# A transformer layer on eight cores: a second PSUM bank for P·V, and a new order of copies on ScalarE

**Profiler page.** How to read it: one execution, slowest core, us unless ns; L and a number is a source line. 1 busy time by engine, 2 the same in 40 slices (tenths; PEclk the granted TensorE clock), 3 DMA queues, 4 the chain that set the end, 5 groups by cost and what they waited for, 6 DMA issues and landing times.

```text
span 85.0 us, 1383 instructions; the slowest of 8 cores (83.7 to 85.0 us)
## 1 busy us (share of the span) xinstructions
PE 73.2 (86%) x482; PEld 55.6 (65%) x482; DVE 69.2 (81%) x164; ACT 52.5 (62%) x91; POOL 35.6 (42%) x48
## 2 busy tenths in 40 slices
PE   3991789999979999999998979999999999999300
PEld 1340779999879657675555457746888889999200
DVE  4654982979989899898999886789999979972990
ACT  6022555219999999999889458945991329208130
POOL 7960169420776458193596492000896000000000
PEclk9999999999999999999999999999999999999995
DMA  0969989999999999999700000000000000000003
GB/s 18 252 89 323 337 267 358 324 343 347 332 351 297 368 367 350 329 333 350 273 11 0 0 0 0 8 0 0 0 0 0 0 0 0 0 0 8 0 0 123
DMA packets 2742, 13.08 MB, mean 154 GB/s; under 512 B 304, under 2 KB 816, under 8 KB 1712
## 3 DMA queue, kind: packets, MB, share of 16 engines
q1 hardware_dynamic: 2592, 12.86, 47.4%
q10 hardware_dynamic: 144, 0.13, 0.5%
HBM read 12.73 MB, written 0.26 MB: 153 GB/s over the span
## 4 chain that ended last, share of the span: by engine, by line
PE 62%; DVE 18%; DMA 7%; ACT 6%; issue 3%; SPq 1%; DVEq 0%
PE ps L1059 18%; DMA x<-x 7%; PE ps L816 7%; PE ps L943 6%; PE ps L909 5%; PE ps L1075 5%; PE ps L967 5%; PE ps L989 4%; PE ps L811 3%; PE ps L859 3%; ACT probs L490 2%; PE ps L1018 2%; DVE kT L618 2%; DVE rope_sum L602 1%; PE ps L977 1%
## 5 line engine op out<-in xcount | busy, mean ns | idle before, releaser
L377 POOL TENSOR_TENSOR gul<-gu_raw,guh 128x256 fp32r<-128x256 f32 x24 | 19.9, 857 | 13.9 <-ACT guh L423 8.7
L490 ACT ACTIVATE probs<-ps 128x384 f32<-128x384 f32 (+1 forms) x24 | 11.5, 533 | 0.9 <-PE ps L943 0.2
L943 PE MATMUL ps<-qT,kT 128*128 128x256 f32 (+2 forms) x32 | 10.3, 385 | 0.0
L909 PE MATMUL ps<-kT,qT 128*128 128x512 f32 (+2 forms) x24 | 8.7, 387 | 0.8 <-ACT qT L437 0.7
L386 POOL TENSOR_TENSOR wdl<-wd_raw,wdh 128x256 fp32r<-128x256 f32 x4 | 5.4, 1371 | 8.4 <-DVE gate_scale L743 8.4
L859 PE MATMUL ps<-warm 128*128 128x512 bf16 x23 | 7.1, 459 | 1.3 <-POOL warm L338 1.3
L647 DVE TENSOR_REDUCE mx<-ps 128x1 f32<-128x384 f32 (+2 forms) x14 | 7.3, 552 | 0.7 <-PE ps L921 0.7
L394 ACT ACTIVATE sd<-mv,epsc 128x1 f32<-128x1 f32 x8 | 2.2, 291 | 7.5 <-DVE mv L564 7.5
L1059 PE MATMUL ps<-gul,x2h 128*128 128x512 f32 (+1 forms) x24 | 6.9, 368 | 0.0
L653 DVE CUSTOM_DVE_ANT_0 ps<-ps,mask_wide 128x512 f32<-128x512 f32 (+1 forms) x10 | 6.4, 690 | 0.2 <-PE ps L909 0.2
L423 ACT ACTIVATE guh<-gu_raw 128x1024 fp32r<-128x1024 f32 x6 | 6.4, 1069 | 0.0
(11 more groups left out here) (127 smaller groups left out, 189.0 us busy)
## 6 DMA issues: line engine op xcount, KB each, us to landing
gu_raw<-gu SPq DMA_DIRECT2D x4, 1024.0 KB, 16.2
wd_raw<-wd SPq DMA_DIRECT2D x1, 2816.0 KB, 16.5
gu_raw<-gu SPq DMA_DIRECT2D x1, 1408.0 KB, 25.9
x<-x SPq DMA_DIRECT2D x4, 256.0 KB, 6.0
wq<-wq SPq DMA_DIRECT2D x1, 1024.0 KB, 9.3
wo_raw<-wo SPq DMA_DIRECT2D x1, 1024.0 KB, 22.5
wk<-wk SPq DMA_DIRECT2D x1, 256.0 KB, 6.1
own<-own SPq DMA_DIRECT2D x1, 256.0 KB, 10.0
```

The source lines that it names most:

```text
L377: ins = pool.tensor_tensor(lo[:, cols], raw[:, cols], hi[:, cols], ALU.subtract)
L490: act.activation(probs[half][:, 2 * pair + e, o:end], ps[:, S_BANK[n % len(S_BANK)], 0:end - o], ACT.Exp, scale=float(SCALE)).then_inc(exp ...
L909: ins = pe.matmul(blocks(max_bank(u), n * len(heads)).rearrange("p (e k) q -> p e k q", k=n), qT[:, j, qb * P:(qb + 1) * P], kT[:, j, head ...
L943: ins = pe.matmul(dst, kT[:, j, e, kb * P:(kb + 1) * P], src, start=(kb < TB - 1), stop=(j == CAPPED and kb == PARTS[part][-1]), skip_grou ...
```

**Starting point.**

| | before |
|---|---|
| median of 2 runs | 86.89 us (86.62 to 87.16) |
| profiled execution, its own time | 87.13 us |
| its span, slowest core (core 5) | 85.0 us (cores 83.7 to 85.0) |
| TensorE matmuls busy | 73.2 us, 86% |
| VectorE busy | 69.2 us, 81% |
| ScalarE busy | 52.5 us, 62% |
| GpSimd busy | 35.6 us, 42% |
| chain that ended last, by engine | PE 62%, DVE 18%, DMA 7%, ACT 6%, issue 3% |

**Reference program.**

```python
# x: (2, 512, 512); 32 query heads, 8 key/value heads, head size 16
a = layernorm(x)
q, k, v = rope(a @ Wq.T), rope(a @ Wk.T), a @ Wv.T
probs = softmax(causal(q @ k.T / sqrt(16)))
x = x + layernorm((probs @ v) @ Wo.T)
f = layernorm(x) / 128
inter = silu(f @ Wgate.T) * (f @ Wup.T)            # 1376 wide
iq = trunc(clip(inter * 128, -128, 127)).astype(int8)
d = trunc(clip((iq @ Wdown.T) * 128, -128, 127)).astype(int8)
out = x + layernorm(d)
```

**Change tried.** PV sums of the second half go to bank 7, which until then takes the transposed maxima; their first product waits for the last of those to be copied and no longer for the first half's sums. On ScalarE the copy of the first half's sums goes from behind the fourth exponential of the last pair to behind the sixth, and the high part of `gu11` goes behind that copy. The high part of `wd3` goes from VectorE, between the two halves' divisions, to ScalarE, behind the first chunk's silu and the high part of `wd1`.

```diff
-S_BANK, PV_BANK, T_BANK = (4, 5, 6), 0, 7
+S_BANK, PV_BANK, T_BANK = (4, 5, 6), (0, 7), 7
...
-BETWEEN = {(2, 2): "gu10", (3, 5): "gu11"}
+BETWEEN = {(2, 2): "gu10"}
...
-        SCALAR += [("T", j + 1)] * (i == T_AFTER and j < 3) + [("O", 0)] * ((j, i) == (3, 3))
-SCALAR += [("O", 1)]
+        SCALAR += [("T", j + 1)] * (i == T_AFTER and j < 3)
+SCALAR += [("O", 0), ("H", "gu11"), ("O", 1)]
...
-                    act.activation(pv_sb[half][:, :], bank(PV_BANK), ACT.Copy).then_inc(pv_copied, 1)
+                    act.activation(pv_sb[half][:, :], bank(PV_BANK[half]), ACT.Copy).then_inc(pv_copied, 1)
...
                 if c < len(WD_ALONG):
                     high(WD_ALONG[c])
+                if c == 0:
+                    high("wd3")
...
             for half in range(2):
                 if half:
-                    high("wd3")
                     copy_oT(0, 1)
...
-                    pe.wait_ge(*((pv_copied, 1) if half else (v_copied, TB)))
+                    pe.wait_ge(*((mt_copied, NPAIR) if half else (v_copied, TB)))
...
-                    ins = pe.matmul(ps[2 * HD * i:2 * HD * (i + 1), PV_BANK, kb * P:S], vone[:, kb, g, :],
+                    ins = pe.matmul(ps[2 * HD * i:2 * HD * (i + 1), PV_BANK[half], kb * P:S], vone[:, kb, g, :],
```

**After the run.** Change in run time: +1.1%.

| | before | changed |
|---|---|---|
| median, all runs on this chip | 87.13 us (86.62 to 87.48, 10 runs) | 88.22 us (87.84 to 89.42, 11 runs) |
| ratio | | 1.0109, 95% interval 1.0081 to 1.0136 |
| profiled execution's span, slowest core | 85.0 us (core 5) | 86.1 us (core 6) |
| GpSimd busy | 35.6 us | 32.6 us |

The changed kernel is slower by 1.1%. All ratios are taken from the fast runs alone, those in which no core was slowed at a lower granted clock. These are lines of its page: the span, the busy times, the chain that ended last, and the group of GpSimd's low part of `wd3`.

What follows compares the result with a forecast made beforehand. At the seam a chain from the last pair's scores through sums, transposes, division and Wo was taken to bound the kernel, with TensorE nearly always busy behind it. Sum: 86.89 - 0.24 = 86.65 us, between 86.2 and 87.1 us.

Steps and rivals of the forecast that it cites:

- The step that failed: GpSimd's low part of wd3, 5.36 us, moves from 59.8 to about 65.2 us, before its use: nothing gained.
- The contrary case: Third chunk's rounding: GpSimd's moved work slows VectorE, 0.5 us lost, 87.15 us; slower by over 2% had chance 0.01.
- The seam: Between the two halves: TensorE's 0.34 us wait goes, but only 0.24 us can arrive at VectorE's reciprocal.

Runs made afterwards that it cites:

- the seam alone: Against the changed kernel, the high part of wd3 put back on VectorE between the halves' divisions; ratio to the kernel before 0.9976 (0.9918 to 1.0035).

**Why the prediction was wrong.**

The change made the kernel 1.1% slower (88.22 us against 87.13, ratio 1.0109, interval 1.0081 to 1.0136). Forecast were 86.65 us, a gain of 0.24 us on the 86.89 us of the first two runs.

**The main cause** is the later place of the high part of `wd3` (the last weight blocks of the down product), which went from VectorE to ScalarE. GpSimd's subtraction of `wd3` waits for it and moves from beside VectorE's long weight subtractions to beside the first chunk's rounding, a row of short VectorE operations. Their total grows from 2.75 to 4.93 us, the third chunk's rounding comes late, and TensorE idles 0.91 us before its third q transposes; these begin 1.07 us later, counted from the first gate product. With this move alone in the kernel before, the ratio was 1.0118 (1.0020 to 1.0216) with the same 0.91 us of idle; with the rest of the change and without the move it was 0.9976 (0.9918 to 1.0035). With the move kept and only one of GpSimd's four pieces made (TensorE read the high part once more in place of the low one), the loss was gone (0.9949, 0.9907 to 0.9990), which clears ScalarE's copy of `wd3`.

**The step that failed** put the move of GpSimd's low part of `wd3` at nothing: 5.36 us of work that starts at about 65.2 us instead of 59.8, ends near 70.6 us and isn't used until behind 76 us. The start was right (65.28 us). But the move was judged by GpSimd's own deadline, and by a duration that belonged to its old neighbours: beside the weight subtractions a piece took 1371 ns, beside the rounding 882 ns, and the four ended at 68.7 us. What it cost VectorE was left out of the sum, and that was 2.18 us, of which 1.07 us reached TensorE. The old trace had a sign of it: of four equal VectorE subtractions of 128x704 the first, begun ahead of GpSimd, took 0.88 us and the other three 1.43 us each. With GpSimd gone the four took 3.38 us instead of 4.93. The work so cost VectorE 1.55 us in its old place too, but VectorE had idle there to take up most of it: 0.15 and 0.84 us once GpSimd was gone.

**The contrary case** of the prediction named the right mechanism, GpSimd beside VectorE's rounding, and the right place, the third rounding that ended 0.06 us before its use. It was sized at 0.5 us, 87.15 us in all, without a source for the 0.5. The trace gave 2.18 us more rounding, less 0.48 us of an earlier start and 0.55 us of idle eaten: 1.15 us. A further 0.07 us went because a VectorE record that follows without idle begins a little before the one ahead of it ends (the second chunk's product began at 70.65 us, the subtraction ahead of it ended at 70.72 us). That leaves 1.08 us, close to the 1.07 measured. The 0.06 us at the edge were no slack: in the changed kernel, where TensorE idled for that very rounding, it also ended 0.06 us before the transposes (77.14 and 77.20 us). So the mechanism of the contrary case set the result, at twice the size it was given.

**What VectorE waits for** can be read off the ends of the single records. In the changed kernel the two engines end in turn: GpSimd at 66.20 us, VectorE at 66.35, GpSimd at 66.95, VectorE at 67.23, GpSimd at 67.82, VectorE at 68.11, GpSimd at 68.70, VectorE at 68.85. A piece always ended 0.59 or 0.60 us after the VectorE operation ahead of it, here and in its old place, so the 0.9 us of its record hold some waiting of its own. The pieces met four VectorE operations (one `f_half`, both `f_q`, one cast to bf16), and each took about 0.55 us more. With a single piece made, just one operation was stretched (0.28 to 0.83 us). With GpSimd's work held back until the first rounding had ended, that rounding took 2.76 us again and the second 3.35 instead of 2.76; the two VectorE products that read one of their two tensors from PSUM kept their 0.88 us beside GpSimd. The Trainium skill, "SBUF — State Buffer", section "SBUF: two separate sides", says that VectorE and GpSimd share a port pair as "an **exclusive lock**, not a bandwidth split", held for the whole instruction, and taken by VectorE for its two-port modes and, against a GpSimd instruction that reads SBUF, for two SBUF inputs. The trace agrees: 0.55 us were added by one piece, about 0.55 for each `f_q`, which has two SBUF inputs, and none to the products with a tensor in PSUM.

**The seam** went about as told, and its small gain was outweighed. TensorE's 0.34 us of idle for the copy of the first half's sums is gone on all cores, and the reciprocal waits for TensorE on none. In the kernel before it did on five of the eight cores, 0.24 us on three, the slowest among them, and 0.08 us on two; on the other three VectorE came late, having idled 1.30 to 1.76 us for the arrival of the down weights. From the last pair's first scores to the first gate product it was 15.11 or 15.12 us on those five cores and up to 15.65 us on the others; in the changed kernel it was 14.80 to 14.96 us on all eight, 0.15 to 0.32 us less than on those five. So the forecast gain of 0.24 us had the right size in the trace. In the time of the whole kernel no gain can be told from noise (0.9976, 0.9918 to 1.0035, with `wd3` left in its old place).

**What to carry to other kernels.**

A GpSimd operation that moves is to be priced by what VectorE does beside it at the new time, and by the idle that VectorE has there, not by its own deadline. Here each piece that met a VectorE operation cost that operation about 0.55 us in both places; beside the long weight subtractions three were met and idle took up most of it, beside the rounding four were met and 1.07 us came through. When a producer such as a cast is moved to an idle engine, follow its consumers too, as they take their work with them into another stage. A short distance between a result and its use, here 0.06 us, may be the handover and no slack; look for idle further up the chain (here 0.55 us) and hold the added time against that.

**What the runs showed of the hardware.**

- Four GpSimd subtractions of 128x256 took 5.36 us beside VectorE subtractions of 128x704 and 3.42 us beside VectorE's short 128x256 operations. In both places VectorE lost time as well: 1.55 us (4.93 against 3.38) over four long operations, 2.18 us over the short ones. The two engines ended strictly in turn, a GpSimd piece 0.59 or 0.60 us after the VectorE operation ahead of it.
- A VectorE subtraction of 128x1536 that had begun ahead of GpSimd was not slowed (1.75 us beside it, 1.74 to 1.76 us in the kernels before and changed); GpSimd's four pieces took 4.23 us instead of 3.42, one of them 2.09 us by itself.
- Stretches bound by this chain repeat closely: the distance of the second and third transposes was 2.70 to 2.71 us on all eight cores before and with the seam alone, 3.75 us with the change, and 3.30 us with GpSimd held back.
